# A graph network's forward pass on one core: one barrier instead of two between parts, a rewritten root stage, and another order of loads and stores in the node stages

## The chip, the cores and the metric

One core of a Trainium2 chip runs the whole program in one launch. The metric is device time in microseconds (us). Line numbers (L118) are those of the kernel before. Engines: PE (TensorE) multiplies, DVE (VectorE) and ACT (ScalarE) work elementwise, POOL (GpSimd) issues the indirect DMAs, SP (SyncE) issues the plain ones.

## What is computed

50,000 nodes and 50,000 edges with 64 channels, in four blocks, each with a residual and a layernorm behind it:

```python
# block 0: message network, segment mean, node network
msg = relu([x[dst], edge_attr] @ W1a + b1a) @ W1b + b1b
x = LN(x + relu([x, mean(msg)] @ W2a + b2a) @ W2b + b2b)
# block 1: two spline convolutions (degree-1 basis, 25 kernels, segment max)
x1 = relu(max_agg(x) + x @ root1 + b1)
x2 = relu(max_agg(x1) + x1 @ root2 + b2)
x = LN(x + [x, x1, x2] @ final_w + final_b)
# block 2: 10 rounds of H = spmm(H), H = H / |H| * tanh|H|, Z += m[l] * H
# block 3: normalised neighbour sum
```

The change touches what stands between all parts, and three parts themselves: the node network of block 0 (**first node stage**, name `net0`), `max_agg + x @ root1 + b1` with its relu (**root stage**, name `conv1`), and the node stage of the second convolution with the final product and the layernorm (**last node stage**, name `conv2`).

## The kernel before, in words

**Parts.** The program is a row of fifteen parts: setup, two counting sorts, tables by source, the segment sum, tables by destination, the first node stage, first convolution, root stage, second convolution, last node stage, ten rounds, a layernorm, a pair sum, and the last layernorm. Each is a `nc.Block` with one instruction stream per engine; semaphores order the streams within it. At the end of a Block all engines meet in a barrier of the Block's own (built with `no_gpsimd_drain=True`, so that POOL isn't drained there). Behind it `end_phase` (L114 to L121) has POOL clear the part's semaphores one by one (L117), sets a second barrier over all engines (L118), in which each engine drains first, and gives the semaphores' numbers back:

```python
        for s in lent:
            nc.gpsimd.sem_clear(s)
        nc.all_engine_barrier()
        for s in lent:
            nc.release_semaphore(s)
```

**Node stages** (`node_pass`, L1333 to L1729). 50,176 padded rows are cut into 28 blocks of 128 partitions x 14 rows (896 rows x 64 channels, 448 KB), each block into two halves of 7 rows. All per-block tiles have two buffers, u = b % 2, and each engine runs a `Fori` over pairs of blocks.

SP loads block b + 2 while b is worked on. For the two stages with a second product (`second`, L1420 to L1428) its order in the body of block b is: wait for `s_m1` (first products of b done; for `conv2` also `s_read1`, L1424, that DVE has read them), load b + 2's table (`conv2` only, L1409) and early inputs (L1402), wait for `s_fin` of b and store b (L1405 to L1407), load b + 2's late inputs. As it is one queue, the loads of b + 3 stand behind the store of b.

In the **first node stage** the early inputs are `hb` (rows of x, 448 KB) and `cnt` (counts, 7 KB), the late ones `y` (x again) and `ldf`. POOL gathers 14 x 128 rows per block with 14 indirect DMAs (L317), two blocks ahead; its gather of block b + 2 waits until DVE has formed the means of b (L1604 to L1617, which read `cnt` and the gathered rows). DVE's step (L1688 to L1700) is: means of block b + 1; second half of block b - 1, its layernorm, `s_fin`; first half of b. ACT loads the indices (L1575) once block b's gather has landed. PE: transposes (L1472), product 1 (L1487), transposes (L1502), product 2 (L1510), with the second pair of one half interleaved with the first pair of the next.

In the **last node stage** DVE's step is (L1701 to L1709): half 0 of b from product 1 (L1633, L1635), second half of b - 1 from product 2 (L1648), first part of its layernorm, half 1 of b (with `s_read1`), rest of the layernorm with L793 and `s_fin` of b - 1, half 0 of b from product 2. The result is stored twice (L2029), to `h_tab[0]`, from which the rounds gather first, and to `x2_rows`, which a later layernorm reads.

The **root stage** has no second product. Per half block: 7 transposes (128 x 64 in), one ACT copy out of PSUM (L1546), 7 products with a 65 x 64 weight whose last row is the bias (L1491), one DVE addition to the segment maxima (L1628, 128 x 448); per block one ACT relu (L1571), a store. SP: wait for `s_read1` of b, load b + 2's maxima (L1409), wait for `s_fin`, store b (L1407), load b + 2's rows (L1402, 256 bytes per descriptor since `x1_rows` has 65 columns).

**Segment maxima.** Rows of nodes without an edge keep what the first sort wrote there: zeros for the first convolution (`empty[0]`, a memset at L454), the bias sb2 for the second (`empty[1]`, one broadcast DMA at L393).

**Rounds** (L2032 to L2242). Each round has 28 blocks of 14 gathers on POOL from `h_tab[half]` (L2119) and stores to the other table; a `Fori` runs two rounds per pass, four times, and the last two rounds stand behind it.

Of the kernel before, what the change touches and what calls it, by code (L numbers as in the profile page):

```python
# [4 lines left out]
F32 = mybir.dt.float32  # L5
# [7 lines left out]
P = 128  # L13
# [8 lines left out]
TN = 2 * T  # L22
CO = NP // P
# [67 lines left out]
def program(nc, A, out):  # L91
# [8 lines left out]
    lent = []  # L100
# [39 lines left out]
    with ctx:  # L140
# [49 lines left out]
        root1 = sb("root1", [D + 1, D])  # L190
# [22 lines left out]
        with nc.Block(no_gpsimd_drain=True) as block, ExitStack() as c:  # L213
# [3 lines left out]
            def _(sp):  # L217
# [12 lines left out]
                ld(root1[0:D, :], A["root1"])  # L230
# [3 lines left out]
                for n in range(2):  # L234
# [4 lines left out]
                ld(spl[1][D:D + 1, 2, :].rearrange("p (j o) -> p j o", j=KS),  # L239
                   A["sb2"].rearrange("(a b n) -> a b n", a=1, b=1).to_broadcast([1, KS, D]))  # L240
                ld(net0_bias[T:T + 1, :, :], A["b2a"].rearrange("(a b n) -> a b n", a=1, b=1).to_broadcast([1, T, D]))
                ld(b1a_rows[:, :, :], A["b1a"].rearrange("(a b n) -> a b n", a=1, b=1).to_broadcast([1, T, D]))
                for row, name in ((W2b[D:D + 1, :], "b2b"), (root1[D:D + 1, :], "sb1"),
                                  (F2[D:D + 1, :], "final_b")):
# [26 lines left out]
            def _(dve):  # L271
# [7 lines left out]
                o.did(v.memset(net0_bias[0:T, :, :], 0.0))  # L279
                o.done()  # L280
# [39 lines left out]
        def sort_by(name, key_i, pos_i, last, last_f, count, messages=False):  # L320

            with ExitStack() as c:
# [53 lines left out]
                with nc.Block(no_gpsimd_drain=True) as block:  # L376
                    @block.sync
                    def _(sp):
# [10 lines left out]
                        else:  # L389
# [3 lines left out]
                            sp.dma_start(empty[1][:, :, :], A["sb2"].rearrange("(a b n) -> a b n", a=1, b=1)  # L393
                                         .to_broadcast([P, TN, D])).then_inc(s_fill, 16)
                            sp.wait_ge(s_fill, 16)
# [16 lines left out]
                        if not messages:  # L412
                            sp.dma_start(pair_s.rearrange(node, l=LO // 2), pair_i[:, :]).then_inc(s_out, 16)
                            sp.wait_ge(s_out, n + 16)
                            sp.wait_ge(s_fill, 16 * (1 + 2 * NU))
# [917 lines left out]
        def node_pass(name, table, index, loads, into, stream=False):  # L1333
# [13 lines left out]
            with ExitStack() as c:  # L1347
# [24 lines left out]
                if mats:  # L1372
# [10 lines left out]
                    w1, w2 = {"net0": (Wcat, W2b), "conv1": (root1, None), "conv2": (R2F, F2)}[name]  # L1383
# [11 lines left out]
                with nc.Block(no_gpsimd_drain=True) as block:  # L1395
                    @block.sync
                    def _(sp):
# [19 lines left out]
                        with sp.Fori(0, HN - 1) as i:  # L1417
                            for u in range(2):
                                b = 2 * i + u
                                if second:  # L1420

                                    sp.wait_ge(s_m1, 2 * (b + 1))
                                    if name == "conv2":
                                        sp.wait_ge(s_read1, 2 * (b + 1))  # L1424
                                        load_table(b + 2, u)
# [853 lines left out]
```

## Time and profile before

| | us |
|---|---|
| median of 3 runs | 11907.91 (11900.61 to 11917.48) |
| the profiled execution, its own time | 11907.46 |
| its span | 11905.6 |
| first node stage, barrier to barrier | 1929.9 to 2531.7 |
| first convolution | 2538.1 to 3593.9 |
| root stage | 3603.7 to 3850.5 |
| second convolution | 3852.3 to 4908.9 |
| last node stage | 4918.5 to 5325.1 |
| ten rounds | 5326.9 to 10514.6 |

The times of the stages are starts on the profile's clock, 0 being the start of the span: the left one is where the engines leave the second barrier, the right one where they leave the Block's own.
### The profile page before, as it was taken

What the parts mean: (1) busy time and instruction counts of PE and PEld (TensorE: products, weight loads), DVE (VectorE), ACT (ScalarE), POOL (GpSimd) and SP (SyncE); (2) the same over time, 40 slices, a digit from 0 to 9 for tenths busy, and PEclk for the clock granted to TensorE, in tenths of its full rate; (3) what the DMA queues carried; (4) which work ended last, traced back from release to release, by engine and by line L of the source; (5) the groups of instructions that cost most, each with busy time, mean ns of one, the idle gap of its engine ahead of it and who ended that gap; (6) DMA issues with size and microseconds to landing.
All of it is one profiled execution on the core that took longest, in us unless ns stands there. A gap on an engine that the chain in (4) does not pass through costs nothing. (4 is left out here: it accounts for less than half of the span.)

```text
span 11905.6 us, 102678 instructions
## 1 busy us (share of the span) xinstructions
PE 4643.0 (39%) x20741; PEld 3066.5 (26%) x20741; DVE 7891.2 (66%) x18080; ACT 2695.0 (23%) x6163; POOL 7716.1 (65%) x8043
## 2 busy tenths in 40 slices
PE   7988944979996888770000000000000000000000
PEld 2445523755556555560000000000000000000000
DVE  8877765557771677677666666667676666655558
ACT  1433422222222222231111111111111111111331
POOL 6536764747770677307676766767676676767665
PEclk9988965579996999885555555555555555555555
DMA  3211133441115211362222222222222222333223
GB/s 94 87 46 46 34 63 104 92 67 26 26 26 138 33 26 25 88 145 51 50 52 48 52 50 48 52 50 51 49 52 48 49 52 54 79 91 103 69 79 122
DMA packets 913987, 748.41 MB, mean 63 GB/s; under 512 B 683659, under 2 KB 686860, under 8 KB 913612
## 3 DMA queue, kind: packets, MB, share of 16 engines
q1 hardware_dynamic: 652844, 486.95, 14.3%
q0 software_dynamic: 257152, 259.02, 13.0%
q14 instruction: 219, 1.79, 0.0%
q10 hardware_dynamic: 3744, 0.19, 0.0%
q8 instruction: 28, 0.46, 0.0%
HBM read 391.39 MB, written 354.17 MB: 63 GB/s over the span
## 5 line engine op out<-in xcount | busy, mean ns | idle before, releaser
L317 POOL DMA_INDIRECT round_g<-h_tab,round_ix x3920 | 3698.4, 943 | 1887.4 <-issue 1706.3
L2138 PE MATMUL round_pC<-round_sc,round_A 128*128 128x64 f32 x560 | 184.7, 426 | 4840.9 <-DVE round_sc L2210 4840.9
L1846 PE MATMUL conv_pU<-spl,conv_zT 128*128 128x320 f32 (+2 forms) x4704 | 1537.5, 456 | 52.5 <-DVE conv_cmb L1966 49.0
L2138 PEld LDWEIGHTS round_pC<-round_sc,round_A 128*128 128x128 f32 x560 | 140.3, 311 | 4885.5 <-issue 4885.5
L2207 DVE TENSOR_TENSOR round_msg<-round_g,round_pW 128x896 f32<-128x896 f32 x280 | 471.6, 1684 | 1051.9 <-DMA round_g<-h_tab,round_ix 1051.9
L1846 PEld LDWEIGHTS conv_pU<-spl,conv_zT 128*128 128x128 f32 (+2 forms) x4704 | 825.3, 195 | 462.8 <-issue 244.9
L1803 POOL DMA_INDIRECT mx_n<-conv_rows,conv_nx x784 | 767.6, 979 | 264.3 <-issue 237.7
L2152 ACT ACTIVATE round_pF<-round_same 128x896 f32<-128x896 f32 x281 | 259.1, 922 | 1845.4 <-DVE round_sc L2210 1833.8
L1796 POOL DMA_INDIRECT conv_g<-y_rows,conv_ix x392 | 392.5, 1001 | 407.9 <-DMA conv_ix<-src_d 267.1
L431 POOL DMA_INDIRECT r_rows<-m_rr,pos_src x392 | 387.9, 990 | 369.6 <-ACT m_rr L595 252.0
L1890 ACT ACTIVATE conv_zT<-conv_pZ 128x256 f32<-128x256 f32 x784 | 299.2, 382 | 1446.1 <-PE conv_pZ L1836 1445.9
L2210 DVE TENSOR_TENSOR_SCAN round_sc<-round_pF,round_msg 128x896 f32<-128x896 f32 x280 | 566.6, 2024 | 10.4
L1953 DVE TENSOR_TENSOR conv_z<-conv_g,conv_co 128x448 f32<-128x448 f32 x560 | 344.4, 616 | 337.3 <-DMA conv_g<-x_rows,conv_ix 152.6
L1966 DVE TENSOR_TENSOR conv_cmb<-conv_pU,conv_co 128x320 f32<-128x320 f32 x784 | 378.4, 483 | 268.4 <-PE conv_pU L1846 267.6
L1975 DVE TENSOR_REDUCE conv_msg<-conv_cmb 128x64 f32<-128x320 f32 x784 | 536.3, 696 | 0.0
L1796 POOL DMA_INDIRECT conv_g<-x_rows,conv_ix x392 | 389.9, 995 | 213.7 <-issue 117.9
L317 POOL DMA_INDIRECT n_net_ga<-sum_s,n_net_ix x392 | 391.7, 999 | 194.5 <-issue 121.9
L1836 PE MATMUL conv_pZ<-ident,conv_z 128*128 128x128 f32 (+1 forms) x2352 | 419.3, 288 | 230.5 <-DVE conv_z L1953 127.0
L2221 DVE TENSOR_REDUCE round_st<-round_sq 128x14 f32<-128x896 f32 x280 | 304.0, 1086 | 307.5 <-ACT round_sq L2165 307.5
L317 POOL DMA_INDIRECT bysrc_gx<-in_x,dst_i x392 | 381.7, 974 | 153.5 <-issue 124.4
L317 POOL DMA_INDIRECT n_z_ga<-z_rows,n_z_ix x392 | 369.8, 943 | 165.1 <-issue 128.3
L2219 DVE TENSOR_TENSOR round_fx<-round_sc,round_fx 128x896 f32<-128x896 f32 x280 | 470.3, 1680 | 9.6
(375 smaller groups left out, 14097.4 us busy)
## 6 DMA issues: line engine op xcount, KB each, us to landing
h_tab<-round_rows SPq DMA_DIRECT2D x280, 448.0 KB, 2.6
round_g<-h_tab,round_ix POOLq DMA_INDIRECT x3920, 2.6
mx_n<-bysrc_empty SPq DMA_DIRECT2D x56, 448.0 KB
n_conv_ga<-mx_n SPq DMA_DIRECT2D x56, 448.0 KB, 3.8
pair_sums<-sum_rows SPq DMA_DIRECT2D x28, 896.0 KB
sum_g<-r_rows SPq DMA_DIRECT2D x28, 462.0 KB, 4.0
x_rows<-n_net_o SPq DMA_DIRECT2D x28, 455.0 KB, 3.6
xd_rows<-bysrc_gx SPq DMA_DIRECT2D x28, 448.0 KB, 2.5
```

The source lines that it names most:

```text
L317: pool.indirect_dma_start(out=dst[:, t, :], out_offset=None, in_=table, in_offset=bass.IndirectOffsetOnAxis(ap=idx[:, t:t + 1], axis=0)).t ...
L431: pool.indirect_dma_start(out=r_rows[:, :], out_offset=bass.IndirectOffsetOnAxis(ap=pos_src[:, m * T + t:m * T + t + 1], axis=0), in_=rr[m ...
L1796: pool.indirect_dma_start(out=g[b % 2][:, t - b * T, :], out_offset=None, in_=table, in_offset=bass.IndirectOffsetOnAxis(ap=ix[:, t:t + 1] ...
L1803: pool.indirect_dma_start(out=into[:, :], out_offset=bass.IndirectOffsetOnAxis(ap=nx[:, t:t + 1], axis=0), in_=rows[b % 2][:, t - b * T, : ...
L1836: x = t_.transpose(pZ[par][0:w, k, :], zr[:, t, k * P:k * P + w], ident[:, :])
L1846: x = t_.matmul(pU[par].rearrange("p j o -> p (j o)"), zT[par][0:w, k, :], splw[0:w, k, :], start=(k == 0), stop=(k == 2))
L1953: v.tensor_tensor(z[u][:, :, k, :], g[u][:, :, 0:D], co1[:, bass.ds((2 * i + u) * T, T), k:k + 1].to_broadcast([P, T, D]), ALU.mult).then_ ...
L1966: v.tensor_tensor(cmb[par][:, :, :], pU[par][:, :, :], co2[:, bass.ds(n, 1), :].rearrange("p a j -> p j a").to_broadcast([P, KS, D]), ALU. ...
L1975: v.tensor_reduce(by_t(msg[u])[:, t, :], cmb[par].rearrange("p j o -> p o j"), AX.X, ALU.add).then_inc(s_cred, 1)
L2207: v.tensor_tensor(by_t(msg[u]), g[u][:, :, :], cols(at(pW, k), D), ALU.mult).then_inc(s_mul, 1)
L2210: v.tensor_tensor_scan(sc[u][:, :], pF[:, 0:TR * D], msg[u][:, :], 0.0, op0=ALU.mult, op1=ALU.add).then_inc(s_scan, 1)
L2219: v.tensor_tensor(fx[u][:, 0:TR, :], by_t(sc[u]), fx[u][:, 0:TR, :], ALU.add).then_inc(s_fix, 1)
```

## The change

Between parts, the second barrier goes; POOL still clears the semaphores, behind the Block's own barrier, while the others go on, and their numbers are given back one part later. The root stage becomes a function of its own, with three buffers, unrolled over its 28 blocks, with 7 transposes of 128 x 128 (two rows of 64 channels side by side) and 7 products with a 128 x 128 weight that holds root1 twice on its diagonal; one ACT copy and one DVE addition per block. Its bias goes into the maxima: a further row of the first convolution's weights, and the fill of `empty[0]`. In the two other node stages SP issues the early loads of b + 2 ahead of the wait and the store of b - 1. The last node stage stores its result once, and round 0 gathers from `x2_rows`, for which POOL's first pass over two rounds stands ahead of the loop. 

```diff
     def end_phase():
+        for s in cleared:
+            nc.release_semaphore(s)
+        cleared[:] = lent
         for s in lent:
             nc.gpsimd.sem_clear(s)
-        nc.all_engine_barrier()
-        for s in lent:
-            nc.release_semaphore(s)
         lent.clear()
...
-                ld(root1[0:D, :], A["root1"])
...
+                for n in range(2):
+                    ld(spl[n][D:D + 1, 2, :]..., A[f"sb{n + 1}"]...)
...
                 sp.wait_ge(s_cp, 1)
+                for k in range(2):
+                    ld(twice_root1[k * D:(k + 1) * D, k * D:(k + 1) * D], A["root1"])
...
+                            for w in range(2):
+                                sp.dma_start(empty[w][:, :, :], A[f"sb{w + 1}"]...).then_inc(s_fill, 16)
+                            sp.wait_ge(s_fill, 32)
...
-                        if not messages:
-                            o.did(v.memset(empty[0][:, :, :], 0.0))
...
+                        def ahead(i):
                             for u in range(2):
                                 b = 2 * i + u
+                                sp.wait_ge(s_m1, 2 * (b + 1))
+                                if name == "conv2":
+                                    sp.wait_ge(s_read1, 2 * (b + 1))
+                                    load_table(b + 2, u)
+                                load_in(b + 2, u, early, s_in)
+                                if not (isinstance(i, int) and i == 0 and u == 0):
+                                    store(b - 1, 1 - u)
+                                    load_in(b + 1, 1 - u, late, s_late)
+                        steps(sp, ahead, HN - 1)
+                        store(NBN - 3, 1)
+                        load_in(NBN - 1, 1, late, s_late)
+                        store(NBN - 2, 0)
+                        store(NBN - 1, 1)
...
+        def root_pass(name, table, row_in, dst):
+            NBUF = 3
...
+                    @block.sync
+                    def _(sp):
+                        def load(b):
+                            sp.dma_start(xr[b % NBUF][:, :, :], row_in(b)).then_inc(s_x[b % NBUF], 16)
+                            sp.dma_start(ga[b % NBUF][:, :, :], blocks(table, TN)[b]).then_inc(s_g[b % NBUF], 16)
+                        for b in range(NBUF):
+                            load(b)
+                        for b in range(NBR):
+                            if b + NBUF < NBR:
+                                sp.wait_ge(s_y, b + 1)
+                                load(b + NBUF)
+                            sp.wait_ge(s_fin, b + 1)
+                            sp.dma_start(blocks(dst, TN)[b], out_t[b % NBUF][:, :, :]).then_inc(s_st[b % NBUF], 16)
...
+                        def turn(b):
+                            pe.wait_ge(s_x[b % NBUF], 16 * (b // NBUF + 1))
+                            ge(pe, s_e, b - 1)
+                            for j in range(T):
+                                x = t_.transpose(pT[b % 2][:, j * P:(j + 1) * P], two_of(xr[b % NBUF], j), ident[:, :])
+                            x.then_inc(s_T, 1)
+                        turn(0)
+                        for b in range(NBR):
+                            if b + 1 < NBR:
+                                turn(b + 1)
+                            pe.wait_ge(s_e, b + 1)
+                            ge(pe, s_y, b - 1)
+                            for j in range(T):
+                                x = t_.matmul(two_of(pU[b % 2], j), xT[b % 2][:, j * P:(j + 1) * P], twice_root1[:, :],
+                                              start=True, stop=True)
+                            x.then_inc(s_m, 1)
...
+                        def copy(b):
+                            act.wait_ge(s_T, b + 1)
+                            ge(act, s_m, b - 1)
+                            a.activation(xT[b % 2][:, :], pT[b % 2][:, 0:T * P], ACT.Copy).then_inc(s_e, 1)
+                        copy(0)
+                        for b in range(NBR):
+                            if b + 1 < NBR:
+                                copy(b + 1)
+                            act.wait_ge(s_y, b + 1)
+                            ge(act, s_st[b % NBUF], 16 * (b // NBUF))
+                            a.activation(out_t[b % NBUF][:, :, :], y[b % NBUF][:, :, :], ACT.Relu).then_inc(s_fin, 1)
...
+                        for b in range(NBR):
+                            dve.wait_ge(s_g[b % NBUF], 16 * (b // NBUF + 1))
+                            dve.wait_ge(s_m, b + 1)
+                            ge(dve, s_fin, b - NBUF + 1)
+                            nc.vector.tensor_tensor(y[b % NBUF][:, :, :], ga[b % NBUF][:, :, :], pU[b % 2][:, 0:TN, :],
+                                                    ALU.add).then_inc(s_y, 1)
+            end_phase()
...
-            WK = D + 1 if width == D else D
+            WK = D + 1
...
-                  [("o", lambda b: blocks(h_tab[0][0:NP, :], TN)[b]), ("o", lambda b: blocks(x2_rows, TN)[b])], stream=True)
+                  [("o", lambda b: blocks(x2_rows, TN)[b])], stream=True)
...
-                                gather(pool, h_tab[half][:, :], at(ix[half], k), g[u], s_g[u])
-                        with pool.Fori(0, NL // 2 - 1) as pr:
+                                gather(pool, x2_rows[:, :] if first and half == 0 else h_tab[half][:, :], at(ix[half], k), g[u], s_g[u])
+                        body(0, first=True)
+                        with pool.Fori(1, NL // 2 - 1) as pr:
```

## Rows read from the trace of the kernel before

**Rows 1.** Windows view, two node stages: window, length, engines' busy us, PEclk, DMA share, GB/s.
```profile
3603.65:3850.51 246.86, 204.06 (x1176) 189.19 (x1176) 36.34 (x57) 75.85 (x84) 0.00 (x0) 0.62 0.57 156
4918.54:5325.13 406.59, 304.50 (x2352) 283.96 (x2352) 316.36 (x701) 130.60 (x168) 0.00 (x0) 0.88 0.63 158
```

**Rows 2.** Waits of SP's own queue, whole span: us in total, times, longest.
```profile
SPq L118 <- PEq L118: 84.9, 15, 10.8
```

**Rows 3.** Line 118 (second barrier), whole span: duration ns min/median/max, first and last start.
```profile
L118 POOLq DRAIN  x15: 46/4611/9192, 25.8 to 11898.5; - x15
```

**Rows 4.** Line 118 in 3850 to 3853 us, after the first convolution's node stage.
```profile
L118 POOLq DRAIN  x1: 46/46/46, 3852.1 to 3852.1; - x1
```

**Rows 5.** Line 117 (the clears) in 3593 to 3604 us.
```profile
L117 POOLq EVENT_SEMAPHORE_RANGE_CLEAR  x21: 44/44/44, 3593.9 to 3595.4; - x21
```

**Rows 6.** Waits in 1990 to 2500 us (first node stage).
```profile
DVE n_net_mean L1609 <- DMA n_net_cnt<-cnt_s: 194.1, 25, 8.8
```

**Rows 7.** Timeline of 2204 to 2232.5 us: start, us, engine, line [idle before <-releaser].
```profile
2204.22 0.54 ACT L1553 ACTIVATE n_net_t<-n_net_pU 128x448 f32<-128x448 f32 x1 [1.75 <-PE n_net_pU L1487]
...
2220.29 0.35 SPq L1407 DMA_DIRECT2D x_rows<-n_net_o  x1
...
2222.37 0.57 SPq L1402 DMA_DIRECT2D n_net_hb<-in_x  x1
...
2229.57 0.17 DVE L1609 TENSOR_SCALAR n_net_mean<-n_net_cnt 128x14 f32<-128x14 f32 x1 [8.54 <-DMA n_net_cnt<-cnt_s]
...
2232.08 0.94 POOL L317 DMA_INDIRECT n_net_ga<-sum_s,n_net_ix  x1 [3.54 <-DVEq L1617]
```

**Rows 8.** Tile n_net_ga in 1932.5 to 1985 us.
```profile
L317 POOL DMA_INDIRECT n_net_ga<-sum_s,n_net_ix x42: 940/944/1439, 1932.6 to 1984.7; - x42
```

**Rows 9.** Tile n_net_ga in 1950 to 2191 us.
```profile
L317 POOL DMA_INDIRECT n_net_ga<-sum_s,n_net_ix x182: 940/944/1832, 1950.1 to 2190.0; - x182
```

**Rows 10.** Tile n_net_ga, the whole stage.
```profile
L1614 DVE TENSOR_TENSOR n_net_hb<-n_net_ga,n_net_mean x28: 1091/1092/1094, 1952.1 to 2491.7; 128x896 f32<-128x896 f32 x28
```

**Rows 11.** DMA issues in 3603 to 3848 us: x count, KB, median us to landing.
```profile
n_conv_xr<-x_rows SPq DMA_DIRECT2D x28, 448.0 KB, 5.7
y_rows<-n_conv_o SPq DMA_DIRECT2D x28, 448.0 KB, 3.8
```

**Rows 12.** Groups by shape in 3603 to 3848 us: busy us, mean ns, idle before.
```profile
L1628 DVE TENSOR_TENSOR n_conv_y<-n_conv_ga,n_conv_pU 128x448 f32<-128x448 f32 x56 | 34.8, 621 | 206.1 <-PE n_conv_pU L1491 206.1
```

**Rows 13.** Timeline of 4926 to 4934 us, TensorE at its low level.
```profile
4926.93 1.73 PE L1472 MATMUL n_conv_pT<-ident,n_conv_hb 128*128 128x128 f32 x7 [37.39 <-DMA n_conv_hb<-y_rows]
...
4929.66 3.36 PE L1491 MATMUL n_conv_pU<-R2F,n_conv_x1T 128*128 128x128 f32 x14 [1.00 <-ACT n_conv_x1T L1546]
```

**Rows 14.** Timeline of 5141 to 5150 us (last node stage), TensorE at its high level.
```profile
5141.26 0.95 PE L1472 MATMUL n_conv_pT<-ident,n_conv_hb 128*128 128x128 f32 x7 [0.69 <-DMA n_conv_hb<-y_rows]
5141.32 0.61 DVE L1635 TENSOR_TENSOR n_conv_t<-n_conv_ga,n_conv_pU 128x448 f32<-128x448 f32 x1
...
5143.55 1.73 PE L1491 MATMUL n_conv_pU<-R2F,n_conv_x1T 128*128 128x128 f32 x14
...
5144.82 1.09 DVE L793 TENSOR_TENSOR n_conv_o<-n_conv_y,n_conv_st 128x896 f32<-128x896 f32 x1
...
5147.29 0.36 SPq L1409 DMA_DIRECT2D n_conv_ga<-mx_n  x1
```

**Rows 15.** DMA issues of the whole span: KB each, median us to landing.
```profile
n_conv_hb<-y_rows SPq DMA_DIRECT2D x28, 448.0 KB, 6.9
```

**Rows 16.** Waits in 4935 to 5320 us (last node stage).
```profile
PE n_conv_pT L1472 <- DMA n_conv_hb<-y_rows: 53.2, 25, 3.5
...
DVE n_conv_y L1633 <- PE n_conv_pU L1491: 30.2, 15, 3.4
...
DVE n_conv_y L1648 <- PE n_conv_pU L1510: 6.0, 16, 1.4
```

**Rows 17.** The page's costliest group.
```profile
L317 POOL DMA_INDIRECT round_g<-h_tab,round_ix x3920 | 3698.4, 943 | 1887.4 <-issue 1706.3
```

More of the change, by code:

```diff
@@ L22 @@
 TN = 2 * T
+NH = (8, 6)
+H0 = (0, 8)
 CO = NP // P
@@ L238, in _ @@
                         ld(spl[n][0:rows, k, :].rearrange("p (j o) -> p j o", j=KS), w[P * k:P * k + rows])
-                ld(spl[1][D:D + 1, 2, :].rearrange("p (j o) -> p j o", j=KS),
-                   A["sb2"].rearrange("(a b n) -> a b n", a=1, b=1).to_broadcast([1, KS, D]))
+                for n in range(2):
+                    ld(spl[n][D:D + 1, 2, :].rearrange("p (j o) -> p j o", j=KS),
+                       A[f"sb{n + 1}"].rearrange("(a b n) -> a b n", a=1, b=1).to_broadcast([1, KS, D]))
                 ld(net0_bias[T:T + 1, :, :], A["b2a"].rearrange("(a b n) -> a b n", a=1, b=1).to_broadcast([1, T, D]))
                 ld(b1a_rows[:, :, :], A["b1a"].rearrange("(a b n) -> a b n", a=1, b=1).to_broadcast([1, T, D]))
-                for row, name in ((W2b[D:D + 1, :], "b2b"), (root1[D:D + 1, :], "sb1"),
-                                  (F2[D:D + 1, :], "final_b")):
+                for row, name in ((W2b[D:D + 1, :], "b2b"), (F2[D:D + 1, :], "final_b")):
                     ld(row, A[name].rearrange("(a n) -> a n", a=1))
@@ L279, in _ @@
                 o.did(v.memset(net0_bias[0:T, :, :], 0.0))
+                o.did(v.memset(twice_root1[:, :], 0.0))
                 o.done()
@@ L1382, in node_pass @@
                     pU = [ps(f"n_{name}_pU{h}", [P, 8, n1], F32, c) for h in range(bufs)] * (3 - bufs)
-                    w1, w2 = {"net0": (Wcat, W2b), "conv1": (root1, None), "conv2": (R2F, F2)}[name]
+                    w1, w2 = {"net0": (Wcat, W2b), "conv2": (R2F, F2)}[name]
                     t2 = [sb(f"n_{name}_t2_{h}", [P, T, D], F32, c) for h in range(2)]
@@ L1416, in _ @@
                             load_in(u, u, late, s_late)
-                        with sp.Fori(0, HN - 1) as i:
+                        def ahead(i):
                             for u in range(2):
                                 b = 2 * i + u
[L1420 to L1425, printed above, removed]
-                                    load_in(b + 2, u, early, s_in)
-                                    store(b, u)
-                                    load_in(b + 2, u, late, s_late)
-                                else:
-                                    if stream:
-                                        sp.wait_ge(s_read1, 2 * (b + 1))
-                                        load_table(b + 2, u)
-                                    else:
-                                        sp.wait_ge(s_g[u], TN * 16 * (i + 1))
-                                        sp.dma_start(ix[u][:, :], index[b + 2]).then_inc(s_ix[u], 16)
-                                    store(b, u)
-                                    load_in(b + 2, u, early, s_in)
-                        for u in range(2):
-                            store(2 * (HN - 1) + u, u)
+                                sp.wait_ge(s_m1, 2 * (b + 1))
[11 more added lines that the diff above has]
+                        store(NBN - 1, 1)
                         for u in range(2):
@@ L2023, in program @@
         conv_pass("conv1", x1_rows[:, :], D + 1, mx_n[0], spl[0])
-        node_pass("conv1", mx_n[0][0:NP, :], None, [("xr", lambda b: blocks(x1_rows, TN)[b][:, :, 0:D], slice(0, D))],
-                  [("o", lambda b: blocks(y1_rows, TN)[b])], stream=True)
+        root_pass("conv1", mx_n[0][0:NP, :], lambda b: blocks(x1_rows, TN)[b][:, :, 0:D], y1_rows)
         conv_pass("conv2", y1_rows[:, :], D, mx_n[1], spl[1])
@@ L2110, in _, with body @@
                     def _(pool):
-                        def body(pr):
+                        def body(pr, first=False):
                             for b in range(PAIR):
```

33 lines of the change are left out of this document (27 added, 6 removed).

## The prediction

> **What bounds the kernel now.** I read the page first, then the windows of each part, then the waits. No one engine bounds the program: it is a row of fifteen parts, each with a bound of its own, so each edit is costed in its part and the gains add up. The rounds take 5188 us and the change leaves their work alone. Four places are touched.
>
> Between parts: SP waits 84.9 us in all at the second barrier, fifteen times [rows 2]. What it waits for is POOL's drain, up to 9.19 us long [rows 3]. Behind the root stage, which issues nothing on POOL, the drain took 46 ns [rows 4], so it follows from POOL's indirect DMAs.
>
> First node stage: DVE waits 194.1 us in 25 goes for the counts [rows 6]. The timeline shows why [rows 7]: the product of the last half of a block was done by 2204.2 (ACT reads it at 2204.22), so `hb` and `cnt` could have been issued there; `hb` is at 2222.37 and `cnt` behind it, because SP stood before the store of 2220.29. The counts arrive at 2229.57, the means come after, and POOL's next block of gathers, 3.54 us late, after those. One block costs 20.0 us: the 28 means run from 1952.1 to 2491.7 [rows 10].
>
> Root stage: 246.9 us at a DMA share of 0.57 and a clock of 0.62 [rows 1]. All engines have gaps; one block goes load, transposes, copy, products, addition, relu, store, and the load of b + 2 stands behind the store of b. A round trip over two buffers makes 8.8 us per block.
>
> Last node stage: 406.6 us at a DMA share of 0.63 [rows 1]. PE waits 53.2 us for the last input rows and hands on 30.2 + 6.0 us to DVE, otherwise DVE is busy [rows 16].
>
> **The sum, part by part.** It is made against the profiled execution's 11907.5 us (span 11905.6 and 1.9 around it), 0.5 below the median.
>
> *Barrier.* All engines leave the Block's barrier within 0.1 us, and what follows starts at once. Gone is the wait of 84.9 us [rows 2]. The clears stay on POOL: 21 take 1.5 us [rows 5], and the longest list has 27. POOL's first instruction of a part mostly waits longer for an index load, so they are covered; where POOL goes first (scatters behind the second sort) it costs some 2 us at most, in a part that ends on other work. Of the 84.9, about 7.8 lie at the end of the program (the last drain starts at 11898.5 [rows 3], behind 13 clears, and the span ends at 11905.6); should something behind the span still drain POOL, they come back. Bounds 0 and 85. I take 85: in the rounds 3,920 gathers follow each other at 943 ns with no drain between [rows 17], so nothing seems to need it.
>
> *First node stage.* In the new order the loads of b + 2 follow `s_m1` of b, some 18 us sooner (2204.2 for 2222.4 [rows 7]), late inputs and store keep their place, one load later (some 1 us, with a block of slack ahead of their readers). POOL then bounds the part. Its free rhythm: the first three blocks have 42 gathers with starts from 1932.6 to 1984.7, 17.8 us per block [rows 8]; 13 later blocks 182 from 1950.1 to 2190.0, 18.5 [rows 9], partly with waits in it. I take 18.2. Block 27 then starts at 1932.6 + 27 x 18.2 = 2424, its gathers end at 2441.5, the means start 2.7 us later, at 2444, against 2491.7 [rows 10]. What follows is the same DVE work. Gain 47; bounds 38 (18.55) and 58 (17.8), and 0 if the counts aren't what is late. DVE waits 7.8 us per block now [rows 6], so its own step of some 12 us lies beneath 18.2, and PE kept up with the 17.8 of the first blocks. Next late are the gathers themselves.
>
> *Root stage.* Per block: 7 transposes (0.95 us at the high level, 1.73 at the low), 14 records of products of 128 x 128 (1.73 and 3.36) [rows 13, 14], one addition of 128 x 896 from PSUM (2 x 621 ns = 1.24 [rows 12]). PE issues transposes of b + 1 ahead of products of b, so of three buffers two count: y of b + 3 needs the rows of b + 4, loaded after y of b + 1. The circle is 5.7 us to land [rows 11], transposes, products, addition and some 0.5 of handovers: 10.1 us at the high level, 12.5 at the low, for two blocks. The clock of 0.62 means about a quarter of the time at 2.4 GHz [rows 1]; it gives 11.9, or 5.95 per block. The rest lies beneath: DMA work is 0.57 x 246.9 = 141 us [rows 1], 5.0 per block, and ACT makes two passes over 128 x 896, each about L793's 1.09 [rows 14], one block ahead. First y after 14 us: in the last node stage the first product ended at 4933.0, 14.5 after the barrier, plus 1.2 for the addition, less 1.7 for the strided load that isn't there [rows 13]. Then 27 x 5.95 = 161, relu 1 and landing of the last store 3.8 [rows 11]: 180 against 246.9. Gain 67. Best case the DMA floor of 5.0: 93. Worst case rows landing in 8.0 us at the low level, 7.4 per block: 28.
>
> TensorE sat waiting for DMA between bursts here and was granted 0.62 [rows 1]. The Trainium skill (TensorE: Matmul & The Clock Gate, section Loop structure matters more than you think) calls a loop that waits for DMA between matmuls the bad shape, since the engine goes cold. By that rule all of the new stage would run at the low level, 6.25 per block, and its gain would be 59 instead of 67; I stay with the row.
>
> *Last node stage.* Loads of b + 2 would go out after `s_read1` (L1635 of the second half ends at 5141.9) instead of behind `s_fin` (L793 ends at 5145.9) and two store issues: 5147.3 [rows 14]. 5.3 us sooner covers PE's waits of up to 3.5 each [rows 16]. DVE then bounds, and at most 30.2 + 6.0 = 36 us go [rows 16]. But PE is busy for 304.5 / 28 = 10.9 us per block and DVE for 316.4 / 28 = 11.3 [rows 1], both with handovers on top, so PE is hardly below DVE, and it drops to the low level at times. I take 25, bounds 0 and 36. The second store leaves 28 x 448 KB less for the DMA engines, which only helps the landing.
>
> *Small edits.* One plain load more in setup, two of them behind a wait, costs some tenths of a us; the memset of `empty[0]` ahead of the first sort goes from DVE and gives about as much back, and a second broadcast of 448 KB lies beside the sort. A 65th weight row costs nothing in a product of 128 columns. Round 0 from another table and one POOL body written out: the same 784 gathers per two rounds. Together 0.
>
> Sum: 85 + 47 + 67 + 25 = 224, so 11907.5 - 224 = 11683.5, taken as 11684.
>
> **The rivals.**
> 1. *Forecast*, as above: 0.66.
> 2. *The drain is a debt.* It lasts 46 ns to 9.19 us [rows 3, 4], so it works something off, and the next part's first gathers could pay for that. For: the spread. Against: the rounds' even 943 ns. 79 of 85 us come back: 11763. Chance 0.12.
> 3. *DMA is the new bound.* The y rows of the last node stage take 6.9 us to land against 5.7 [rows 11, 15], so landing grows with load. With 8.0 us at the low level the root stage gains 28 and the last stage 8: 11684 + 39 + 17 = 11740. Chance 0.15. The Trainium skill (DMA: Bandwidth & Descriptors, section Latency and other measured facts) has HBM access at 0.2 us on average and 2 us at high load; as an estimate, 1.8 us more on each landing would cost 0.9 per block, 24 us of this.
> 4. *An early load doesn't help the first node stage*, because the late thing is the gather or the index load of ACT: 11684 + 47 = 11731. Against: rows 6 name the counts. The edit then doesn't do what it says. Chance 0.05.
> 5. *Slower.* Without a drain POOL's descriptor work piles up and each gather costs more. The place is the rounds, where POOL's gathers are nearly the whole time (3,920 x 943 ns and as long a row of issue gaps [rows 17]); the point of decision is 224 us / 3,920 = 57 ns per gather. At 90 ns it is 3,920 x 0.09 = 353 us: 12037. Against: no drift from the first to the last gather, though none was drained in between. Chance 0.02.
>
> **How the numbers follow.** Best case 85 + 58 + 93 + 36 = 272: 11636. Rivals 2 to 4 end at 11763 or below, and the forecast's own low terms (38, 28, 0, and the last barrier's 7.8 lost) at 11764, so the range is 11636 to 11765; outside lie rival 5 and pairs of rivals. A change under about 0.2% (24 us) can't be told from none. All cases but rival 5 gain over 100 us: faster 0.96; two or three rivals at once, with a loss elsewhere, could end near zero: same 0.02; slower 0.02.
>
> **What would show it.** No row of a POOL drain between parts, and each part's first load within 0.2 us of the Block's barrier; the first gathers of a part at 943 ns (right) or longer (rival 2). In the first node stage SP's loads of `hb` right behind the last L1487 product, no wait for `cnt`, and 17.8 to 18.5 us per block on POOL. In the root stage 28 additions 5 to 6.3 us apart, with DMA share 0.75 to 0.95; rows landing in 7 us or more speak for rival 3. In the last stage steps of 12.3 to 13 us on DVE. The forecast is wrong if the first three stages together gain less than 100 us or the parts that aren't touched grow.

## The result and the profile after

The changed kernel takes 11761.39 us (median of 4 runs, 11746.93 to 11767.91) against 11909.24 us before, measured beside it: ratio 0.9872, 95% interval 0.986 to 0.9883. It is faster by 148 us where 224 were forecast.

Where the time went is read off part by part in the two profiled executions, from the moment a part is released to the moment its engines have met again, in us. The changed kernel's was the shortest of its four, 11746.93 us, so the parts add up to 160.5 us less and not to 148:

| part | before | after |
|---|---|---|
| first sort | 700.7 | 694.3 |
| second sort | 883.0 | 968.2 |
| first node stage | 601.8 | 568.6 |
| root stage | 246.9 | 152.1 |
| last node stage | 406.6 | 380.5 |
| rounds | 5187.7 | 5192.1 |
| between the parts and at the end | 85.4 | about 0 |
| the other parts | | within 4 us of before each |

The windows of the three stages that the change meant, in the changed kernel (columns as in [rows 1]):

```profile
1981.07:2549.63 568.56, 510.14 (x2520) 428.67 (x2520) 309.46 (x731) 140.71 (x224) 402.63 (x392) 0.62 0.42 92
3602.97:3755.07 152.10, 91.75 (x588) 86.09 (x588) 30.47 (x28) 51.60 (x56) 0.00 (x0) 0.81 0.91 254
4807.83:5188.36 380.53, 295.59 (x2352) 277.87 (x2352) 315.43 (x701) 129.06 (x168) 0.00 (x0) 0.89 0.58 135
```

Against [rows 1] the root stage now has a DMA share of 0.91 and a granted clock of 0.81 for 0.62. No row of a POOL drain is left between the parts [rows 3].

The surprise is a part that the prediction left out: the second sort is 85.2 us longer, as much as the barriers gave. Its waits before, in 734 to 1617 us (engine, what it was about to do, what it waited for: us in total, times, longest):

```profile
DVE bydst_oh_lo L474 <- issue: 27.4, 135, 0.2
```

and in the changed kernel, in 721 to 1689 us:

```profile
DVE bydst_oh_lo L477 <- issue: 98.6, 120, 7.3
PE bydst_pH L701 <- DVE bydst_oh_lo L477: 62.2, 12, 5.9
```

"Issue" means that DVE waited for nothing that the profile shows, and TensorE then waited for DVE. The places are found in the timeline of DVE after (start, us, engine, line):

```profile
1219.37 0.17 DVE L567 TENSOR_TENSOR pos_dst<-bydst_rank 128x14 f32 x1
1226.29 0.55 DVE L477 TENSOR_SCALAR bydst_oh_lo<-iota_lo,bydst_lo_f 128x392 f16<-128x392 f16 x2 [6.74 <-issue]
```

In between lies the jump back of the loop in which the sort ranks its keys (`steps`, L89). The trace's branch records show this branch twelve times in both kernels, eleven times with a jump back: from 1083.6 to 1553.9 us before, 42.8 us apart, and from 1071.2 to 1626.4 after, 50.5 apart. Eleven times 7.7 us is 85. Behind each jump DVE's next record follows after 3.5 to 4.0 us, where it took 0.3 before, and some 2.0 us more are lost ahead of L477. These two places make about 5.4 of the 7.7 us; the rest comes in steps of 0.4 us or so further on in the pass. In the same stretch a queue is busy that was not before. The DMA view of 1100 to 1600 us after (queue, kind: packets, MB, share):

```profile
q14 instruction: 52, 0.43, 0.4%
```

and of 1100 to 1550 us before:

```profile
q14 instruction: 2, 0.02, 0.0%
```

That is some ten packets of 8192 bytes per 100 us. Their times in the trace tie them to DVE's loop: 0.7 to 1.2, 1.1 to 1.5, 4.2 to 4.7, 6.6 to 7.3 and 28 to 31 us behind each jump one of them starts, in some passes with a further one between. Before, the two in 450 us follow no such pattern. So DVE's code is fetched again on each pass. The Trainium skill (Runtime: NRT & Kernel Launch, section Instruction fetch mechanics) says that a taken branch to a page of code outside the two that are held makes the engine wait for a fetch. The trace agrees, with its gaps of 3.5 to 4.0 us. The section gives 16 KiB, or 256 instructions, for a page; two of these would hold a loop of 205 instructions wherever it begins, and here the loop stalls all the same, with packets of 8192 bytes.
### The profile page after: what moved, and what is told of

Its sections match the earlier page's. It is cut to its first block and busy times, and to the rows that moved or that the text cites. A ratio compares the mean times of both kernels' runs of the same rounds, so it can differ in the third digit from the quotient of the medians.

```text
span 11745.1 us, 100488 instructions
## 1 busy us (share of the span) xinstructions
PE 4441.4 (38%) x20153; PEld 3030.8 (26%) x20153; DVE 7871.7 (67%) x18051; ACT 2671.0 (23%) x6135; POOL 7741.8 (66%) x8043
## 5 line engine op out<-in xcount | busy, mean ns | idle before, releaser
L321 POOL DMA_INDIRECT round_g<-h_tab,round_ix x3528 | 3328.4, 943 | 1335.1 <-issue 1139.0
L1922 PE MATMUL conv_pU<-spl,conv_zT 128*128 128x320 f32 (+1 forms) x4704 | 1483.7, 453 | 86.1 <-DVE conv_cmb L2042 80.1
L1922 PEld LDWEIGHTS conv_pU<-spl,conv_zT 128*128 128x128 f32 (+1 forms) x4704 | 873.0, 199 | 393.9 <-issue 94.4
L321 POOL DMA_INDIRECT round_g<-x_rows,round_ix x392 | 370.0, 944 | 519.4 <-SPq L2155 393.2
L1872 POOL DMA_INDIRECT conv_g<-y_rows,conv_ix x392 | 389.6, 994 | 301.9 <-DMA conv_ix<-src_d 160.5
L321 POOL DMA_INDIRECT n_net_ga<-sum_s,n_net_ix x392 | 402.6, 1027 | 169.3 <-issue 123.9
```

Source lines behind the costliest of these rows:

```text
L321: pool.indirect_dma_start(out=dst[:, t, :], out_offset=None, in_=table, in_offset=bass.IndirectOffsetOnAxis(ap=idx[:, t:t + 1], axis=0)).t ...
L1872: pool.indirect_dma_start(out=g[b % 2][:, t - b * T, :], out_offset=None, in_=table, in_offset=bass.IndirectOffsetOnAxis(ap=ix[:, t:t + 1] ...
L1922: x = t_.matmul(pU[par].rearrange("p j o -> p (j o)"), zT[par][0:w, k, :], splw[0:w, k, :], start=(k == 0), stop=(k == 2))
```

## Experiments

The first four ask whether the place of the loop is the cause, and what the barrier is worth by itself.

**after_pad4**, the changed kernel with

```diff
+                        for w in range(4 if name == "bydst" else 0):
+                            o.did(v.memset(junk[:, 0, 0, w:w + 1], 0.0))
                         dve.wait_ge(s_key, 16)
```

> The changed kernel, with four one-column clears of a scratch tile put at the head of DVE's work in the second sort and nothing else; they move DVE's second loop of that sort (205 instructions) from place 998 in its instruction stream back to 1002, where it stands in the kernel before. Theory A, placement: the second sort went from 883.0 to 968.2 us because this loop is fetched again in each pass (a gap of 3.5 to 4.0 us at the jump back and some 2 us after it); with the old place the sort takes 883 +- 3 us, the gaps are gone, and the kernel takes 11761.4 - 85 = 11676 us (11665 to 11690). Theory B, the missing barrier or the added loads of the bias tile slow the sort: it stays at 968 us and the kernel at 11761 us.

Measured: 11670.9 us (11655.17 to 11675.02, 4 runs), ratio to before 0.9798 [0.9781, 0.9814]. The second sort takes 882.6 us, and its waits read as before:

```profile
DVE bydst_oh_lo L479 <- issue: 28.0, 134, 1.1
```

Four more instructions made the kernel 90 us faster, and DVE's next record now follows each jump after 0.3 us. Theory B falls.

**bar_only**, the kernel before with

```diff
     def end_phase():
+        for s in cleared:
+            nc.release_semaphore(s)
+        cleared[:] = lent
         for s in lent:
             nc.gpsimd.sem_clear(s)
-        nc.all_engine_barrier()
-        for s in lent:
-            nc.release_semaphore(s)
         lent.clear()
```

> The kernel before with the new end of a part alone (no barrier, the semaphores given back one part later). DVE's second loop in the second sort stands at place 998, as in the changed kernel. Theory A, placement: the 14 gaps of the barriers go (-85 us with the end of the program) and the second sort takes 968 us (+85), so that the sum is 11909 us, within 15 us. Theory B, the added bias loads or the moved memset slow that sort: it keeps 883 us and the kernel takes 11824 us. Theory C, the gaps were a debt of the gathers that the next part pays: the sorts and stages behind them grow, and the kernel takes 11909 us with the second sort near 883 us.

Measured: 11906.1 us (10 runs), ratio 0.9999 [0.9989, 1.0009]; second sort 966.9 us, the jump back with gaps of 3.5 to 3.7 us. Taking the barriers away alone is worth nothing here, since it also moves the loop.

**bar_pad4**, the same with the four clears of after_pad4.

> The last kernel (only the end of a part changed) with the four clears, which put DVE's loop at place 1002 again. Theory A, placement: second sort 883 us, kernel 11909 - 85 = 11824 us (11815 to 11835): the barrier is worth its whole 85 us and nothing is paid later. Theory B, the missing barrier itself slows the sort: 968 us and 11909 us. Theory C, a debt: 11909 us with the second sort at 883 us.

Measured: 11822.36 us (4 runs), ratio 0.993 [0.9913, 0.9946]; second sort 878.5 us. So the barrier gives its 85 us and nothing is paid back: the debt of rival 2 is ruled out.

**before_pad124**, the kernel before with 124 clears in that place for 4.

> The kernel before, barriers and all, with 124 such clears at the head of DVE's work in the second sort: its second loop stands at place 1126, which is 998 + 128, and the fetches in the trace are of 8192 bytes. The clears themselves add 5 to 15 us. Theory A, placement, with a pattern that repeats every 128 places: the loop shows the gaps at each jump back, the second sort takes 968 + 5 to 15 us, the kernel 12000 us. Theory B, something else than the place: the second sort takes 888 to 898 us and the kernel 11920 us. Should it be so while four clears in the changed kernel do bring 85 us back, the pattern is another than every 128 places.

Measured: 11990.96 us (one run). The second sort takes 971.5 us, with gaps of 3.5 to 3.8 us at the jump back:

```profile
DVE bydst_oh_lo L476 <- issue: 98.3, 123, 7.1
```

The loop is slow at this place too, with all barriers there, so the missing barrier isn't needed for it.
The next four start from after_pad4 and take up the sizes in the root stage and the first node stage.

**root_4buf** has

```diff
-            NBUF = 3
+            NBUF = 4
```

> The changed kernel with the four clears (11671 us, root stage 149.4 us), and four buffers in the root stage for three. The stage ran at 5.0 us per block with a DMA share of 0.93. Theory A, the DMA engines are the bound: a fourth buffer buys nothing, stage 147 to 152 us, DMA share 0.92 to 0.95. Theory B, the prediction's circle (load, transposes, products, addition: 10.1 us at the high level of the clock for two blocks, which is also 5.05 per block) is the bound: over three blocks it gives 3.4 to 4.2 us per block, stage 105 to 130 us.

Measured: 11650.75 us (one run). The root stage's window:

```profile
3526.33:3654.26 127.93, 82.77 (x588) 77.97 (x588) 30.48 (x28) 51.29 (x56) 0.00 (x0) 0.86 1.04 302
```

127.9 us for the 149.4 of after_pad4, additions 4.08 us apart. The circle bounds with three buffers, and 5.0 us per block is no floor.

**root_2buf** has `NBUF = 2`.

> The same with two buffers in the root stage. The prediction said that one buffer is used up by the order of TensorE (transposes of the next block ahead of the products), so that of two only one counts: the whole circle of 10.1 to 12.5 us for each block, stage 280 to 350 us, above the 246.9 of the kernel before; the kernel 11800 to 11870 us. Rival: pairing and unrolling bring the gain and the third buffer little: stage under 180 us.

Measured: 11798.03 us (one run):

```profile
3523.31:3802.20 278.89, 128.83 (x588) 121.12 (x588) 30.46 (x28) 52.25 (x56) 0.00 (x0) 0.62 0.52 139
```

278.9 us, a hair under the range; additions 9.68 us apart. Of two buffers one counts, as the prediction had it; the rows landed in 4.1 us, which is why it is below 10.1. Pairing and unrolling without the third buffer would have made the stage longer than before (246.9).

**root_half_load** loads the table's rows only for the first three blocks, and uses those for the others too:

```diff
-                            sp.dma_start(ga[b % NBUF][:, :, :], blocks(table, TN)[b]).then_inc(s_g[b % NBUF], 16)
+                            if b < NBUF:
+                                sp.dma_start(ga[b % NBUF][:, :, :], blocks(table, TN)[b]).then_inc(s_g[b % NBUF], 16)
...
-                            dve.wait_ge(s_g[b % NBUF], 16 * (b // NBUF + 1))
+                            dve.wait_ge(s_g[b % NBUF], 16)
```

> The same with three buffers, where the table's rows (ga) are loaded for the first three blocks only and used again for the rest, so that the root stage leaves a third of its transfers out. Theory A, DMA engines: their floor falls from 5.0 to 3.3 us per block, and the next bound is the circle, with a quicker landing of 4 to 5 us 8.5 to 11 for two blocks: 4.2 to 5.0 us per block at a DMA share of 0.65 to 0.8, stage 125 to 145 us. Theory B, the circle with its landing of 5.6 us bounds already: 149 us as before.

Measured: root stage 135.8 us (kernel 11675.98 us, one run), DMA share 0.74; additions 4.39 us apart, rows landing in 4.5 us for 5.7. Two blocks take 8.8 us for 9.8: the 1.2 us of quicker landing is about all of the 1.0 saved. So transfers act here through the length of the circle. The expectation's ranges for A fit as numbers, but its reason, a floor at 5.0, is the one that root_4buf ruled out.

**net_light** leaves out the subtraction of the mean in the first node stage's layer norm, and makes its last product one by 1:

```diff
-            o.did(v.tensor_tensor(y, y, cols(st[:, 0, :], D), ALU.add))
-            o.done()
+            if not light:
+                o.did(v.tensor_tensor(y, y, cols(st[:, 0, :], D), ALU.add))
+                o.done()
...
+            if light:
+                return v.tensor_scalar(dst, y, 1.0, None, ALU.mult)
             return v.tensor_tensor(dst, y, cols(st[:, 2, :], D), ALU.mult)
```

> The changed kernel with the four clears (first node stage 574.1 us, 392 gathers of 1030 ns on the mean where 940 to 944 is the usual one), where the layer norm of the first node stage leaves out the subtraction of the mean (a TENSOR_TENSOR over 128 x 896) and does its last product (another) as a multiplication by the constant 1 (a TENSOR_SCALAR). In the trace the gathers of 1.0 to 1.8 us all lie beside a TENSOR_TENSOR or COPY of DVE, those beside TENSOR_SCALAR or TENSOR_REDUCE are of usual length. Theory A, such an operation of DVE holds POOL's gather back: two of five full operations per block go, so the excess of 87 ns falls to 50 to 60 ns, and the stage is 11 to 16 us shorter (558 to 563 us), although DVE isn't its bound. Theory B, the long gathers come from the load on the DMA engines, or at random: mean 1030 ns and 574 us as before.

Measured: first node stage 572.1 us, gathers 1032 ns on the mean (kernel 11647.17 us, one run, of which the stage explains only 2 us; the rest is spread over parts that are equal in both). Theory A's numbers failed. The timeline shows why:

```profile
2206.62 1.20 POOL L321 DMA_INDIRECT n_net_ga<-sum_s,n_net_ix  x1 [0.30 <-issue]
2207.07 0.63 DVE L800 TENSOR_SCALAR n_net_o<-n_net_y 128x896 f32<-128x896 f32 x1
```

The product that I put in holds a gather up too, though it is a TENSOR_SCALAR, and with two operations less DVE's others met other gathers. That the load on the DMA engines lengthens them isn't shown either: all long ones still lie beside an operation of DVE.

The last four take the parts of the change one by one, and look for the end of the root stage.

**order_only**, the kernel before with SP's new order in the two node stages of two products and nothing else:

```diff
-                        with sp.Fori(0, HN - 1) as i:
+                        def ahead(i):
...
                                     load_in(b + 2, u, early, s_in)
-                                    store(b, u)
-                                    load_in(b + 2, u, late, s_late)
+                                if not (isinstance(i, int) and i == 0 and u == 0):
+                                    store(b - 1, 1 - u)
+                                    load_in(b + 1, 1 - u, late, s_late)
```

> The kernel before, where only SP's order in the first and the last node stage is the new one (loads of b + 2 ahead of the store of b); barriers, root stage and both stores of the last stage stay. The changed kernel had the first node stage 33.2 us shorter and the last 26.1. Theory A, the order brings both: first node stage 566 to 571 us, last 380 to 388 us, kernel 11907 - 33 - 25 = 11849 us (11840 to 11860). Theory B, the last stage gained from the store that went (448 KB less per block): last stage 395 to 406 us, kernel 11865 to 11875 us.

Measured: 11858.55 us (5 runs), ratio 0.996 [0.9946, 0.9975]; first node stage 576.2 us, last 379.2. The order brings the whole gain of the last stage (27.4 us), but in the first 25.6 and not 33, which is outside the range of theory A.

**store_only**, the kernel before with

```diff
-                  [("o", lambda b: blocks(h_tab[0][0:NP, :], TN)[b]), ("o", lambda b: blocks(x2_rows, TN)[b])], stream=True)
+                  [("o", lambda b: blocks(x2_rows, TN)[b])], stream=True)
```

and round 0 written out with `x2_rows` as its table.

> The kernel before, where only the second store of the last node stage goes and round 0 gathers from the other table. Theory A (as the prediction had it, the store only helps the landing): last stage 400 to 406.6 us, kernel 11901 to 11907 us. Theory B: last stage 382 to 395 us, kernel 11883 to 11895 us. The rounds took 5187.7 us before and 5192.1 in the changed kernel; if round 0's table or the written-out body costs that, they take 5191 to 5194 us here and 5186 to 5190 in the other kernels of this call.

Measured: 11896.73 us (10 runs), ratio 0.9991 [0.9981, 1.0]; last stage 395.6 us. Neither range: the store alone gives 11 us, and behind the first block PE's wait for `hb` falls from 53.2 us [rows 16] to 39.4. That this is so because SP's loads then stand behind one store and not two is likely, but was not tried. The two gains don't add up; once the loads go first, the store is worth nothing more. The rounds took 5195.9 us here, 5189.1 in order_only, but equal code gave 5188.6 and 5196.4 in other kernels, so whether round 0's table costs some us stays open.

**root_only**, the kernel before with `root_pass` of the change, its bias in the first convolution, and no clear of `empty[0]`:

```diff
-        node_pass("conv1", mx_n[0][0:NP, :], None, [("xr", lambda b: blocks(x1_rows, TN)[b][:, :, 0:D], slice(0, D))],
-                  [("o", lambda b: blocks(y1_rows, TN)[b])], stream=True)
+        root_pass("conv1", mx_n[0][0:NP, :], lambda b: blocks(x1_rows, TN)[b][:, :, 0:D], y1_rows)
```

> The kernel before, where only the root stage is the new one, with its bias moved into the first convolution; DVE's second loop of the second sort stays at place 1002. Theory A, the parts add up: root stage 149 to 153 us against 246.9, second sort 880 to 886 us in spite of the second load of the bias tile, kernel 11907 - 96 = 11811 us (11803 to 11820). Theory B, the added bias loads or the moved memset slow the sorts, or the bias slows the first convolution: 5 us or more longer in one of them, kernel above 11820 us.

Measured: 11801.53 us (4 runs), ratio 0.9916 [0.99, 0.9933], 9.5 us below the 11811 of theory A and 1.5 outside its range. Root stage 150.2 us; second sort 881.8; first convolution 1051.4 for 1055.9; first sort 694.6 for 700.7. The clear that left DVE there can't be worth these 6 us by its work: it took 0.81 us, and DVE then stood 1.44 us more for its keys. The time lies in the sort's first loop, whose passes take some 12.0 us in `before` and bar_only, which have the clear, and 11.0 in `after` and root_only, which don't. No instruction packets come with the slower passes, and the cause stays open.

**root_5buf** has `NBUF = 5` in after_pad4.

> The changed kernel with the four clears and five buffers in the root stage. Four buffers gave 127.9 us, 4.08 us per block at a DMA share of 1.04 and 302 GB/s, so the 5.0 us per block that the prediction called the floor of the DMA engines isn't one. Theory A, four buffers have reached the real floor: 124 to 129 us again, with longer landings (7 us or more), kernel 11645 to 11655 us. Theory B, the circle still bounds: over four blocks 2.5 to 3.4 us per block, stage 85 to 112 us, kernel 11615 to 11640 us.

Measured: 11642.23 us (4 runs), ratio 0.9777 [0.9761, 0.9794]:

```profile
3527.87:3653.81 125.94, 79.87 (x588) 74.38 (x588) 30.46 (x28) 51.21 (x56) 0.00 (x0) 0.89 1.07 307
```

Additions are 4.01 us apart, hardly less than with four buffers, so the circle no longer bounds. What bounds now is the issue of the transfers or the transfers themselves, at 307 GB/s: SP's queue spends 112.9 of the 125.9 us issuing them, in the middle of the stage almost without a pause, and the load of the maxima takes 2.59 us to issue on the mean, where it took 0.95 with two buffers. The DMA share of 1.07 speaks for the DMA engines as what holds the queue up; whether a second queue would bring more wasn't tried. This version beats both kernels: 263 us below the one before, 119 below the changed one (by the medians 11905.65, 11642.23 and 11761.39, the last from another measurement).

## Why the prediction came out as it did

**The step that failed** is "Small edits ... Together 0", and behind it the opening assumption that parts which aren't touched keep their time. It costed the edits by what they execute, not by what they move. The removed barrier instructions put DVE's loop in the second sort four places earlier, and that cost 85 us. With it put back the kernel takes 11670.9 us, 13 below the forecast of 11684. That closeness is luck too, for misses cancel in it: against their terms the root stage gave 30 us more, the first node stage 19 less, the last one 4 less, and the first sort 5.5 where nothing was forecast. That the range held 11761 was luck: its upper end came from rival 2, which did not happen, and from low ends of all terms at once, of which the root stage missed on the other side. The closing list did name this sign: by it the forecast is wrong where parts that aren't touched grow, and one grew by 85 us.

**Barrier, 85.** Right in size and mechanism, with nothing of it paid later (bar_pad4). Only at the program's end a little stays, 0.8 us after the last part for 8.0.

**First node stage, 47.** The mechanism held. SP's loads now go out behind the product of the last half, well before the next block needs them:

```profile
2077.26 1.77 PE L1483 MATMUL n_net_pU<-Wcat,n_net_x1T 128*128 128x64 f32 x14
...
2079.21 0.58 SPq L1405 DMA_DIRECT2D n_net_hb<-in_x  x1
2079.98 0.81 SPq L1405 DMA_DIRECT2D n_net_cnt<-cnt_s  x1
```

and the wait for the counts [rows 6] is replaced by one for the gathers (1990 to 2500 us):

```profile
DVE n_net_mean L1605 <- DMA n_net_ga<-sum_s,n_net_ix: 208.5, 27, 19.4
```

The size was off. The means run from 2003.4 to 2515.3, 18.96 us per block for 18.2. The rhythm was taken from the first blocks [rows 8, 9], in part from a time when DVE hadn't much to do yet. The prediction's own list of what is next late ended at "the gathers themselves", without asking what lengthens them:

```profile
2080.22 1.09 DVE L784 TENSOR_TENSOR n_net_y<-n_net_y,n_net_st 128x896 f32<-128x896 f32 x1
2080.30 1.83 POOL L321 DMA_INDIRECT n_net_ga<-sum_s,n_net_ix  x1 [0.30 <-issue]
```

The gather that starts just behind this TENSOR_TENSOR of DVE over 128 x 896 takes 1.83 us, the usual one 0.94. Of the stage's 392 gathers 65 take over 1 us, and all lie beside such an operation; but not each that meets one is long, 24 that met L796's alone took 0.94. Since POOL no longer stops for the counts, more gathers meet one: their mean is 1027 to 1038 ns in four kernels with the new order (after, after_pad4, order_only, root_5buf) and 999 to 1008 in three without (before, bar_only, root_only). The Trainium skill (SBUF — State Buffer, section SBUF: two separate sides) tells of a pair of ports that DVE and GpSimd share as a lock, and says that descriptors can't be written while DVE holds it with an operation in a two-port mode. The timeline agrees in that long gathers lie beside operations of DVE; which mode these ran in, no trace shows. net_light, which took one such operation away and changed another, brought no gain, so that removal as a cure isn't shown. Over kernels of equal code in this stage it takes 596.0 to 601.8 us without the order (six) and 568.6 to 581.6 with it (seven), on the mean 598.7 and 574.5. The term is worth 24 us, outside the bounds of 38 to 58. The changed kernel's profiled 33 was luck in part: its last means start 27.7 us sooner after the barrier, and the other 5.5 us lie behind them, in 34.4 us for 40.0, a stretch that varies from 34.4 to 44.2 us among the kernels with the new order.

**Root stage, 67.** It gave 95. The circle was right (root_2buf, root_4buf), and so was the head: the first addition ends 13.5 us into the stage, forecast 14, and the stage ends 3.9 us behind the last, forecast 4.8. The additions after:

```profile
L1804 DVE TENSOR_TENSOR n_conv_y<-n_conv_ga,n_conv_pU x28: 1086/1089/1089, 3615.5 to 3750.2; 128x896 f32<-128x896 f32 x28
```

134.7 us over 27 blocks is 4.99 each, not 5.95. The step that missed is "the clock of 0.62", kept from the stage before; the stage was granted 0.81. The groups show the engine mostly at its high level: products

```profile
L1778 PE MATMUL n_conv_pU<-twice_root,n_conv_xT 128*128 128x128 f32 x392 | 61.4, 322 | 0.0
```

61.4 / 28 = 2.19 us per block, between the 1.73 and 3.36 of [rows 13, 14]. The transposes took 35.5 / 28 = 1.27. For two blocks 11.9 us were forecast and 9.98 measured. Of these 1.9 us the faster transposes and products make about 1.0 (the forecast's mix of levels has 1.54 and 2.97 for them), the addition of 128 x 896 at 1.09 for 1.24 and the landing at 5.6 for 5.7 together 0.25, and the rest is in the handovers, where neighbouring instructions overlap. By the rule of the Trainium skill that the prediction weighed (TensorE: Matmul & The Clock Gate, section Loop structure matters more than you think) the stage would have stayed low and gained 59. TensorE does wait for DMA in every block, 72.4 us in all, and yet the granted clock rose with its shorter pauses; with two buffers and longer ones it was 0.62. So the trace bears out the direction of the rule, but not that all of this stage runs low.

The "DMA floor of 5.0" happened to equal the result and was wrong. It came from the sum of packet times, 0.57 x 246.9, and that sum isn't fixed work: it fell from 141 us to 1.04 x 127.9 = 133 at four buffers, and a share of 1.0 is not the end either. The least that was reached is 4.0 us per block at 307 GB/s.

**Last node stage, 25.** It gave 26.1, and order_only 27.4. PE's wait for `hb` [rows 16] fell away as the longest, and DVE's for PE with it (4830 to 5185 us):

```profile
DVE n_conv_y L1644 <- PE n_conv_pU L1506: 5.7, 10, 2.0
DVE n_conv_y L1629 <- PE n_conv_pU L1487: 5.7, 8, 3.2
```

**Rivals.** The debt is ruled out by bar_pad4. The slower one, too: gathers of the rounds stay at 943 ns. DMA as a new bound in the root stage is ruled out for three buffers: rows land in 5.6 us. That an early load doesn't help is wrong by order_only. None of the five was what took 85 us.

## What to carry to other kernels

An edit that removes or adds instructions moves every loop behind it in that engine's stream, and its code may then be fetched anew on each pass. When an untouched part changes its time, look for "issue" waits right behind the jump back and for packets of the instruction queue, and try a few idle instructions ahead of the loop before giving up on the edit. Bound a stage by its circle of waits and try one more buffer; the busy share of the DMA engines times the stage is not a floor.

## What the runs showed that I had not expected

- Four instructions of place are worth 84 to 90 us (11906.1 to 11822.36, and 11761.39 to 11670.9), and 124 cost 84 (11990.96 against 11907.16): 7.7 us per pass, of which 3.5 to 4.0 are at the jump back and 2.0 soon after it.
- A gather on POOL that meets a 128 x 896 operation of DVE can take up to 1.86 us for 0.94.
- With work left to fetch, 28 blocks of 3 x 448 KB ran at 302 to 307 GB/s with a landing of 6.3 to 7.0 us for the loads, 5.6 to 6.6 at 254 GB/s.
